# A branch-prefetch hint at the head of every engine loop of a graph network and expert layer

## The chip, the cores and the metric

The kernel runs on one core of a Trainium2 chip. The metric is the device time of one execution in microseconds (us), as the median of several runs. Engines are named as in the profile: PE (TensorE matmuls) and PEld (its weight loads), DVE (VectorE), ACT (ScalarE), POOL (GpSimd), SP (SyncE). A "q" behind an engine's name (DVEq, PEldq) marks what its sequencer does by itself: register arithmetic, branches, waits, DMA issues.

## The reference, cut to what matters

```python
# x: 16 batches of 512 nodes, 128 features; adj: 16 x 512 x 512; all float32
def gnn(x, adj, ...):                       # 5 layers
    A, h = (adj != 0), x
    for l in range(5):
        m = einsum('bnd,de->bne', h, weight[l])
        agg = einsum('bij,bid->bjd', A, m)
        h = gru_cell(agg, h, w_ih, w_hh, b_ih, b_hh)
    return h * mask[..., None]
def ffn(x, ...):                            # 16 experts, the best 2 of each row
    logits = x @ gate_w + gate_b
    vals, idx = top_k(logits, 2)
    moe = sum of softmax(vals) * (relu(x @ w1[idx] + b1[idx]) @ w2[idx] + b2[idx])
    return layernorm(x + moe) * gamma + beta
x = x + gnn(layernorm(x), adj, nodemask, ...)
x = x + ffn(layernorm(x), ...)
```

## The kernel before

Every engine has its own program, written out by hand with semaphores, in three stages that follow each other.

**Groups (stage 1, the graph network).** The 16 batches go in 8 groups of two. A group has 10 steps: 5 layers, each for both batches in turn. A step is a chain over the engines. PE sums the neighbours (`aggregate`, L603 and L606), ACT copies the sum into its high part (`split_agg`, L821), DVE makes the low part `agg_lo` (L1012), and PE then multiplies both parts by the fused weights (`mm3`, L576 to L578). ACT makes the gate `r_sb` (L873) from that, DVE multiplies by it (L1164) and adds up the candidate (L1179), ACT takes the tanh `n_sb` (L889), and DVE makes the new state (L1184, L1189, L1192). While DVE and ACT are at that, PE does the nine hidden-gate matmuls of the next step, which need POOL's low part of the state (L473). In between, DVE has the extra work of a table, such as adding the finished batch of the group before into `x1` (`post_x1`, L1020), which stands in step 0 and in step 9.

The function `groups` (L300) writes group 0 out, runs groups 1 to 6 as a loop (L305, 6 turns), and writes group 7 out again without a loop. PE, DVE, ACT and POOL each have that loop.

**Pairs (stage 2, the experts).** 72 pairs of 128-row tiles. `pairs` (L311) writes the first 12 out, runs 48 in a loop of 4 turns of 12 (L315), and writes the last 12 out. PE reads the experts' numbers into registers (`values_load`, L323) at the head of a turn and after every second pair.

**Batches (stage 3).** The sum and the last norm, 16 batches. `batches` (L331) has a loop of 2 turns of 4 (L336), on all five engines.

SP has three loops besides: the loads of the adjacency (L374, 7 turns of two loads), and two for the expert rows (L404 and L410, 2 turns each).

A loop turn has in the built program, waits and register instructions included and a matmul counted once: in groups 400 instructions on PE (340 of them matmuls, each of which is a weight load and a matmul on the chip), 309 on DVE, 147 on ACT, 56 on POOL; in pairs 497, 114, 76 and 86. The loop is closed by a compare-and-branch, whose target is the loop's first instruction. On DVE seven instructions stand between the head of the groups loop and the first of L1020.

Of the kernel before, what the change touches and what calls it, by code (L numbers as in the profile page):

```python
# [29 lines left out]
def build(nc, x, adj, nodemask, weight, w_ih, w_hh, b_ih, b_hh, gate_w, gate_b, w1, b1, w2, b2, gamma, beta, out):  # L30
    B, N, D = x.shape
    L = weight.shape[0]
    E, _, F = w1.shape
    K = 2
    C = N // P
# [3 lines left out]
    G = B // S  # L39
# [4 lines left out]
    SLOTS = 12  # L44
    TILES += -TILES % (2 * SLOTS)
    PAIRS = TILES // 2

    EARLY = (K * (B - S) * N - E * (P - 1)) // P // (2 * SLOTS) * (2 * SLOTS)
# [8 lines left out]
    with ctx:  # L58
# [242 lines left out]
        def groups(eng, step):  # L301

            for k in range(ST):
                step(0, k, True, False)
            with eng.Fori(1, G - 1) as g:  # L305
                for k in range(ST):
                    step(g, k, False, False)
            for k in range(ST):
                step(G - 1, k, False, True)

        def pairs(eng, unit):  # L311

            for p in range(-2, SLOTS):
                unit(p, p, 0)
            with eng.Fori(1, PAIRS // SLOTS - 1) as i:  # L315
                for u in range(SLOTS):
                    unit(i * SLOTS + u, SLOTS + u, i)
            for p in range(PAIRS - SLOTS, PAIRS + 2):
                unit(p, p, PAIRS // SLOTS - 1)

        def map_values(eng, values, most):

            _, loaded = nc.values_load_multi_w_load_instructions(  # L323
                values, engines=[eng.engine], min_val=0, max_val=most, bass_reorder=False,
                skip_runtime_bounds_check_because="sums of counts from 0 on that the shapes bound, or clipped to these bounds on the chip")
            return loaded
# [4 lines left out]
        def batches(eng, unit):  # L331

            first, turns = RING + 1, (B - 3 - (RING + 1)) // RING
            for b in range(-3, first):
                unit(b, b)
            with eng.Fori(0, turns) as i:  # L336
                for q in range(RING):
                    unit(i * RING + (first + q), first + q)
            for b in range(first + turns * RING, B + 2):
                unit(b, b)  # L340
# [8 lines left out]
        def _(sp):  # L349
# [21 lines left out]
                sp.wait_ge(experts_split, i - 1)  # L371
                sp.dma_start(raw[i % 2][:, :].rearrange("p (a b) -> p a b", a=src.shape[1]), src).then_inc(loaded_raw[i % 2], 16)

            with sp.Fori(1, G) as g:  # L374
                for s in range(S):
                    sp.wait_ge(edges_ready[s], g)
                    sp.dma_start(adj_raw[s][:, :, :], adj[bass.ds(g * S + s, 1), :, :].rearrange("b (c p) j -> p (b c) j", p=P)).then_inc(loaded_adj[s], 16)
# [6 lines left out]
            def load_slots(i, reused):  # L384
                for u in range(SLOTS):
                    if not reused and u == 2:
                        place_biases(sp, b2_parts, F, D)
                    if not reused and u == SLOTS - 2:
                        sp.wait_ge(t_done, G * ST)
                    if reused:  # L390
                        sp.wait_ge(res_sent[u], i * 2 * 16)
                    for j, row in enumerate(tile_values(sp, i * (2 * SLOTS) + (2 * u + MAP_ROWS), 2, E * REGION)):
                        sp.dma_start(slot[u][:, j, :], dispatched[bass.ds(row, P), :]).then_inc(slot_loaded[u], 16)
                    if isinstance(i, int) and i == 1 and u >= SLOTS - E // 2:
                        if u == SLOTS - E // 2:
                            sp.wait_ge(map_ready, 2)
                        pad_regions(2 * (u - (SLOTS - E // 2)))
# [3 lines left out]
                sp.wait_ge(row_sent[s], (G - 1) * C * K * 16)  # L401
            load_slots(0, False)
            load_slots(1, True)
            with sp.Fori(2, EARLY // (2 * SLOTS)) as i:  # L404
                load_slots(i, True)
            sp.wait_ge(map_ready, 3)
            sp.wait_ge(padded, (E + 1) * 16)
            for s in range(S):
                sp.wait_ge(row_sent[s], G * C * K * 16)
            with sp.Fori(EARLY // (2 * SLOTS), PAIRS // SLOTS) as i:  # L410
                load_slots(i, True)

            for u in range(SLOTS):
# [5 lines left out]
            def move(b, static):  # L419
# [6 lines left out]
                if static >= 2:  # L426
                    q = (static - 2) % RING
                    sp.wait_ge(final_ready, b - 1)
                    sp.dma_start(out_rows[:, bass.ds((b - 2) * C, C), :], final[q]).then_inc(final_stored[q], 16)

            batches(sp, move)
            for q in range(RING):
                sp.wait_ge(final_stored[q], B // RING * 16)

        @block.gpsimd
        def _(pool):
# [89 lines left out]
            for s in range(S):  # L526
                low_part(s, s)
            groups(pool, step)

            pool.wait_ge(z_done, G * ST)  # L530
# [13 lines left out]
            def send_results(p, static, turn):  # L544
# [10 lines left out]
                if static in LAST_SEND:  # L555
                    send_rows(G - 1, *LAST_SEND[static])

            pairs(pool, send_results)
            for u in range(SLOTS):
                pool.wait_ge(res_sent[u], PAIRS // SLOTS * 2 * 16)  # L560

            def norms(b, static):
                if 0 <= static < B:
                    rstd_of(b, norm3_ready, norm3[static % RING], power3_ready, rstd3_ready)
                if 0 <= static + 1 < B:
                    q = (static + 1) % RING
                    pool.tensor_tensor(x_beta[q], x1[:, bass.ds((b + 1) * C, C), :], beta_sb[:, None, :].to_broadcast([P, C, D]), ALU.add).then_inc(x_beta_ready, 1)

            batches(pool, norms)  # L570

        @block.tensor
        def _(pe):
# [137 lines left out]
            hidden_gates(0, 0)  # L711

            groups(pe, step)
            pe.wait_ge(x1_ready, G * S - 1)
            for half in range(2):
# [16 lines left out]
            def unit(p, static, turn):  # L732
# [53 lines left out]
                if down:  # L786
# [12 lines left out]
                    last.then_inc(down_done, 1)  # L799

            pairs(pe, unit)

            def add_up(b, static):

                if 0 <= static < B:
# [7 lines left out]
                    pe.matmul(ps_y[q][:, :], lhsT=ident[:, :], rhs=y1[q], start=False, stop=True).then_inc(y_ready, 1)  # L814

            batches(pe, add_up)

        @block.scalar
        def _(act):
# [96 lines left out]
            act.wait_ge(bias_ready, 1)  # L916
            split_agg(0)
            groups(act, step)
            place_biases(act, b1_parts, 0, F)
            post_norm(G - 1, 0)  # L920

            def unit(p, static, turn):
# [19 lines left out]
                if static in LAST_COPY:  # L943
                    post_copy(G - 1, LAST_COPY[static])

            pairs(act, unit)

# [20 lines left out]
        def _(dve):  # L969
# [146 lines left out]
            def extras(g, k, at, first, last):  # L1116

                for work in VECTOR_WORK.get((k, at), []):
                    name, _, n = work.partition(" ")
                    n = int(n or 0)  # L1120
                    if name == "x1":
                        if not (first and k == 0):
                            post_x1(*((g, 0) if k else (g - 1, 1)))
                    elif name == "edges":
                        if not last:
                            s, half = divmod(n, 2)
                            if half == 0:
                                v.wait_ge(loaded_adj[s], (g + 2) * 16)
                                v.wait_ge(agg_done, g * ST + ST - S + s + 1)
                            made = make_edges(g + 1, s, slice(half * C // 2, (half + 1) * C // 2))  # L1130
                            if half:
                                made.then_inc(edges_ready[s], 1)
                    elif name.startswith("prep"):
                        if not last:
                            (prep_stats if name == "prep_stats" else prep_moments)(g + 1, n)
                    elif not first:
                        if name == "logits":
                            post_dest(g - 1, n)
                        if name in PARTS:
                            post_gate(g - 1, n, PARTS.index(name))  # L1140
                        else:
                            (post_stats if name == "post_stats" else post_moments)(g - 1, n)
# [173 lines left out]
```

## Time and profile before

| | us |
|---|---|
| runs | 917.93, 919.96, 920.1 |
| median of the runs | 919.96 |
| span of the profiled execution, first to last instruction | 918.1 |
| PE busy | 828.7 (90%) |
| DVE busy | 745.5 (81%) |
| ACT busy | 547.3 (60%) |
| POOL busy | 521.7 (57%) |

The page shows the profiled execution's own time as its span alone, 918.1 us; no time around it is shown. The three runs beside it lie between 0.2 us under and 2.0 us above that. Busy leaves out register, branch, wait and DMA-issuing instructions. By time, the groups take the first 612 us or so, the pairs end at about 840 us, and the batches take what is left. The granted clock is a mean over a stretch: 1.00 is 2.4 GHz throughout, and a stretch at half of it ran at 1.2 GHz.

### The profile page before, as it was taken

The page shows a single profiled execution, that of the slowest core. Times are in us where ns is not written, and L with a number is a line of the kernel's source. Part 1 is how long each engine was busy: PE and PEld are TensorE (multiplying, and loading weights), DVE is VectorE, ACT ScalarE, POOL GpSimd, SP SyncE. Part 2 cuts the span into 40 slices and gives each one's busy share as a digit, 9 for nine tenths or more (in the row PEclk, how much of TensorE's full clock was granted, in tenths as well). Part 3 has the DMA queues.
Part 4 walks back from the last instruction along what each step waited for, and adds up shares of the span by engine and source line. Part 5 has one row for each costly group of instructions (what it writes and reads, how often), then busy time and mean ns, then how long its engine had stood idle before and what let it go on. Part 6 is the DMA issues. An engine that isn't in the chain of part 4 may idle for free.

```text
span 918.1 us, 17888 instructions
## 1 busy us (share of the span) xinstructions
PE 828.7 (90%) x4642; PEld 675.5 (74%) x4643; DVE 745.5 (81%) x2437; ACT 547.3 (60%) x1096; POOL 521.7 (57%) x570
## 2 busy tenths in 40 slices
PE   6988999899999999999989999949979999995873
PEld 4666887687777778778768778739879999995331
DVE  5889989789799888978978988976865777774697
ACT  5665776585675676667567667535443455454584
POOL 3355328335535634823832742662878888887596
PEclk9999999999999999999999999979998999998897
DMA  9424101300300200210220100012334333320773
GB/s 294 116 70 149 58 1 37 104 0 26 113 0 20 89 30 12 81 47 3 70 67 0 35 12 1 30 43 69 91 102 115 101 100 101 91 72 24 219 224 105
DMA packets 77199, 67.09 MB, mean 73 GB/s; under 512 B 8833, under 2 KB 63021, under 8 KB 77132
## 3 DMA queue, kind: packets, MB, share of 16 engines
q1 hardware_dynamic: 68272, 49.39, 18.5%
q0 software_dynamic: 8704, 16.93, 5.2%
q14 instruction: 49, 0.40, 0.1%
q8 instruction: 18, 0.29, 0.1%
q10 hardware_dynamic: 156, 0.07, 0.0%
HBM read 44.07 MB, written 23.28 MB: 73 GB/s over the span
## 4 chain that ended last, share of the span: by engine, by line
PE 28%; issue 24%; POOL 21%; DVE 18%; ACT 3%; SPq 3%; DMA 2%; DVEq 0%; POOLq 0%; ACTq 0%
POOL dispatched L489 11%; POOL halves L473 6%; PE bank L797 4%; DVE d_sb L1184 3%; PE bank L576 3%; PE bank L759 2%; PE bank L578 2%; PE bank L577 2%; DVE t_sb L1179 2%; PE bank L747 2%; POOL norm L466 2%; SPq L362 2%; DVE norm L1290 2%; POOL result L552 2%; PE bank L749 1%
## 5 line engine op out<-in xcount | busy, mean ns | idle before, releaser
L473 POOL TENSOR_TENSOR halves<-h,halves 128x512 fp32r<-128x512 f32 x80 | 103.4, 1292 | 256.4 <-ACT halves L821 255.7
L489 POOL DMA_INDIRECT dispatched<-payload,slots x128 | 137.1, 1071 | 35.1 <-issue 35.1
L873 ACT ACTIVATE r_sb<-bank,bias_rz 128x512 f32<-128x512 f32 x80 | 54.8, 685 | 141.4 <-PE bank L578 141.4
L929 ACT ACTIVATE adj_raw<-bank 128x512 f32<-128x512 f32 x72 | 43.0, 598 | 107.7 <-PE bank L750 107.7
L576 PE MATMUL bank<-halves,w_hh_hi 128*128 128x512 f32 x240 | 95.6, 398 | 9.5 <-POOL halves L473 9.5
L821 ACT ACTIVATE halves<-bank 128x256 fp32r<-128x256 f32 (+1 forms) x188 | 93.0, 515 | 11.1 <-PE bank L769 8.8
L578 PE MATMUL bank<-halves,w_hh_hi 128*128 128x512 f32 x240 | 95.0, 396 | 0.0
L577 PE MATMUL bank<-halves,w_hh_lo 128*128 128x512 f32 x240 | 94.8, 395 | 0.0
L603 PE MATMUL bank<-edges_all,halves 128*128 128x512 f32 x320 | 89.9, 403 | 0.0
L606 PE MATMUL bank<-edges_all,halves 128*128 128x512 f32 x320 | 87.2, 394 | 0.4 <-DVE halves L1174 0.4
L889 ACT ACTIVATE n_sb<-t_sb,cols 128x256 f32<-128x256 f32 x160 | 72.6, 502 | 22.9 <-DVE t_sb L1179 20.3
L1164 DVE SCALAR_TENSOR_TENSOR t_sb<-bank,cols,r_sb 128x512 f32<-128x512 f32 x80 | 59.8, 747 | 29.9 <-ACT r_sb L873 29.5
L821 ACT ACTIVATE agg_hi<-bank 128x512 fp32r<-128x512 f32 x116 | 69.1, 595 | 21.9 <-PE bank L606 18.8
L576 PE MATMUL bank<-agg_lo,w_fused_hi 128*128 128x512 f32 x160 | 65.4, 408 | 16.7 <-DVE agg_lo L1012 16.7
L1184 DVE TENSOR_TENSOR d_sb<-h,n_sb 128x256 f32<-128x256 f32 x160 | 75.5, 509 | 4.9 <-ACT n_sb L889 4.2
L466 POOL TENSOR_TENSOR norm<-norm,exponent 128x4 f32<-128x4 f32 x48 | 56.0, 1168 | 40.2 <-DVE norm L989 28.7
L606 PEld LDWEIGHTS bank<-edges_all,halves 128*128 128x128 f32 x320 | 59.5, 188 | 16.0 <-DVE halves L1174 2.9
L1012 DVE TENSOR_TENSOR agg_lo<-bank,agg_hi 128x512 fp32r<-128x512 f32 x80 | 54.9, 687 | 17.6 <-ACT agg_hi L821 16.9
L603 PEld LDWEIGHTS bank<-edges_all,halves 128*128 128x128 f32 x320 | 58.4, 189 | 12.0
L577 PE MATMUL bank<-agg_hi,w_fused_lo 128*128 128x512 f32 x160 | 63.5, 397 | 0.0
L578 PE MATMUL bank<-agg_hi,w_fused_hi 128*128 128x512 f32 x160 | 63.5, 397 | 0.0
L576 PEld LDWEIGHTS bank<-halves,w_hh_hi 128*128 128x128 f32 x240 | 45.1, 188 | 23.1 <-POOL halves L473 12.2
(218 smaller groups left out, 2449.4 us busy)
## 6 DMA issues: line engine op xcount, KB each, us to landing
adj_raw<-in_adj SPq DMA_DIRECT2D x16, 1024.0 KB, 5.2
edges_all<-result SPq DMA_DIRECT2D x32, 256.0 KB, 3.1
adj_raw<-dispatched SPq DMA_DIRECT2D x120, 65.0 KB, 1.9
payload<-in_L_ffn_w SPq DMA_DIRECT2D x8, 512.0 KB, 3.6
out_x<-adj_raw SPq DMA_DIRECT2D x16, 256.0 KB, 2.2
dispatched<-payload,slots POOLq DMA_INDIRECT x128
h<-dispatched SPq DMA_DIRECT2D x24, 65.0 KB
dispatched<-pad SPq DMA_DIRECT2D x17, 65.0 KB
```

The costliest lines, as they stand in the source:

```text
L466: pool.tensor_tensor(norm[:, :, 1], norm[:, :, 1], exponent[:, :], ALU.pow).then_inc(powered, 1)
L473: pool.tensor_tensor(h_lo[s], h[s][:, :], h_hi[s].bitcast(FP32), ALU.subtract).then_inc(h_lo_ready, 1)
L489: pool.indirect_dma_start(out=dispatched[:, :], out_offset=bass.IndirectOffsetOnAxis(ap=slots[s][:, c * K + k:c * K + k + 1], axis=0), in_ ...
L576: pe.matmul(ps, lhsT=w_hi, rhs=v_lo, start=start, stop=False)
L577: pe.matmul(ps, lhsT=w_lo, rhs=v_hi, start=False, stop=False)
L578: return pe.matmul(ps, lhsT=w_hi, rhs=v_hi, start=False, stop=stop)
L603: pe.matmul(ps_agg[:, :], lhsT=ht_hi[s][:, c, :], rhs=edges[s][:, c, :], start=(c == 0), stop=False)
L606: last = pe.matmul(ps_agg[:, :], lhsT=ht_lo[s][:, c, :], rhs=edges[s][:, c, :], start=False, stop=(c == C - 1))
L821: return act.activation(o, i, ACT.Copy)
L889: act.activation(n_sb[:, half], t_sb[:, half], ACT.Tanh, bias=cols[:, 2:3]).then_inc(n_ready, 1)
L1164: v.scalar_tensor_tensor(t_sb[:, :], ps_hn[:, :], cols[:, 5:6], r_sb[:, :], ALU.add, ALU.mult).then_inc(rh_done, 1)
L1184: v.tensor_tensor(d_sb[:, half], h[s][:, half], n_sb[:, half], ALU.subtract).then_inc(d_ready, 1)
```

## The change

```diff
-            with eng.Fori(1, G - 1) as g:
+            with nc.Fori(1, G - 1, engines=[eng.engine], hint_back_edge=True) as g:
                 for k in range(ST):
                     step(g, k, False, False)
...
-            with eng.Fori(1, PAIRS // SLOTS - 1) as i:
+            with nc.Fori(1, PAIRS // SLOTS - 1, engines=[eng.engine], hint_back_edge=True) as i:
...
-            with eng.Fori(0, turns) as i:
+            with nc.Fori(0, turns, engines=[eng.engine], hint_back_edge=True) as i:
...
-            with sp.Fori(1, G) as g:
+            with nc.Fori(1, G, engines=[sp.engine], hint_back_edge=True) as g:
...
-            with sp.Fori(2, EARLY // (2 * SLOTS)) as i:
+            with nc.Fori(2, EARLY // (2 * SLOTS), engines=[sp.engine], hint_back_edge=True) as i:
...
-            with sp.Fori(EARLY // (2 * SLOTS), PAIRS // SLOTS) as i:
+            with nc.Fori(EARLY // (2 * SLOTS), PAIRS // SLOTS, engines=[sp.engine], hint_back_edge=True) as i:
```

On DVE, at the head of the groups loop, the program reads so (`ISA` is the register work of the loop's index; the row above is the entry into the loop):

```order
@@ -108,4 +108,5 @@
 L973 TENSOR_SCALAR edges_all<-adj_raw 128x1024
 L305 UNCONDITIONAL_BRANCH
+L305 BRANCH_PREFETCH_HINT
 L305 ISA
 L1164 SCALAR_TENSOR_TENSOR t_sb<-bank,cols,r_sb 128x512
```

The hint is the first instruction of every turn, and what stood there is one place later. On PE, at the head of the pairs loop, where the read of the experts' numbers follows:

```order
@@ -1106,4 +1107,5 @@
 L798 MATMUL bank<-w_parts,agg_lo 128x128
 L315 UNCONDITIONAL_BRANCH
+L315 BRANCH_PREFETCH_HINT
 L315 ISA
 L323 TENSOR_LOAD xn
```

The same one row is added at every other loop head. In a run the hints are executed 12 times on each of PE, DVE, ACT and POOL (6 turns, 4 and 2) and 13 times on SP.

## Rows read from the trace of the kernel before

**Rows 1.** The page, busy time, share of the span and instructions of each engine.

```profile
PE 828.7 (90%) x4642; PEld 675.5 (74%) x4643; DVE 745.5 (81%) x2437; ACT 547.3 (60%) x1096; POOL 521.7 (57%) x570
```

**Rows 2.** All waits: engine, line, releaser: us in total, times, longest us.

```profile
DVE t_sb L1164 <- ACT r_sb L873: 29.5, 47, 2.0
...
DVE x L1020 <- issue: 13.5, 5, 2.8
```

**Rows 3.** Line 305: engine, operation, count: duration in ns, minimum, median, maximum; starts.

```profile
L305 ACTq COMPARE_BRANCH  x6: 40/45/54, 167.3 to 536.5; - x6
...
L305 PEldq COMPARE_BRANCH  x6: 76/210/242, 168.1 to 537.3; - x6
```

**Rows 4.** The same line on DVE alone, one back edge (243 to 247 us).

```profile
L305 DVEq COMPARE_BRANCH  x1: 63/63/63, 243.8 to 243.8; - x1
L305 DVEq FUSED_REGOPS  x1: 63/63/63, 246.6 to 246.6; - x1
```

**Rows 5.** DVE in time behind it: start, us, line, operation, [idle before <-releaser].

```profile
246.91 0.75 DVE L1164 SCALAR_TENSOR_TENSOR t_sb<-bank,cols,r_sb 128x512 f32<-128x512 f32 x1 [1.99 <-ACT r_sb L873]
...
248.22 0.68 DVE L1179 TENSOR_TENSOR t_sb<-bank,t_sb 128x512 f32<-128x512 f32 x1
251.50 1.12 DVE L1020 SCALAR_TENSOR_TENSOR x<-bank,cols,x 128x128 f32 x4 [2.60 <-issue]
...
253.21 0.68 DVE L1012 TENSOR_TENSOR agg_lo<-bank,agg_hi 128x512 fp32r<-128x512 f32 x1
```

**Rows 6.** DVE in time, same work in the loop's first turn (group 1).

```profile
101.73 0.68 DVE L1179 TENSOR_TENSOR t_sb<-bank,t_sb 128x512 f32<-128x512 f32 x1
102.33 1.12 DVE L1020 SCALAR_TENSOR_TENSOR x<-bank,cols,x 128x128 f32 x4
```

**Rows 7.** DVE in time, same work in group 7, written out behind the loop.

```profile
541.00 0.75 DVE L1164 SCALAR_TENSOR_TENSOR t_sb<-bank,cols,r_sb 128x512 f32<-128x512 f32 x1 [1.99 <-ACT r_sb L873]
...
542.87 1.11 DVE L1020 SCALAR_TENSOR_TENSOR x<-bank,cols,x 128x128 f32<-128x128 f32 x4
```

**Rows 8.** DMA queues, one turn of groups (243 to 317 us): packets, MB, share.

```profile
q14 instruction: 5, 0.04, 0.2%
```

**Rows 9.** DMA queues, back edges of pairs (713.5 to 800 us).

```profile
q14 instruction: 1, 0.01, 0.0%
```

**Rows 10.** PE in time, step 0 of group 3, around DVE's late `agg_lo`.

```profile
251.99 0.40 PE L578 MATMUL bank<-halves,w_hh_hi 128*128 128x512 f32 x1
253.95 0.50 PE L576 MATMUL bank<-agg_lo,w_fused_hi 128*128 128x512 f32 x1 [1.56 <-DVE agg_lo L1012]
```

**Rows 11.** PE in time, first fused matmul of groups 1 (steps 0, 1), 2, 3 and 7.

```profile
98.81 0.39 PE L576 MATMUL bank<-agg_lo,w_fused_hi 128*128 128x512 f32 x1
...
105.72 0.40 PE L576 MATMUL bank<-agg_lo,w_fused_hi 128*128 128x512 f32 x1
...
170.18 0.39 PE L576 MATMUL bank<-agg_lo,w_fused_hi 128*128 128x512 f32 x1
...
245.28 0.40 PE L576 MATMUL bank<-agg_lo,w_fused_hi 128*128 128x512 f32 x1
...
539.38 0.40 PE L576 MATMUL bank<-agg_lo,w_fused_hi 128*128 128x512 f32 x1
```

**Rows 12.** Stretch 179.1 to 187.3 us: busy us of each engine, PEclk (granted clock), DMA share, GB/s.

```profile
179.10:187.30 8.20, 8.20 (x31) 6.46 (x32) 6.71 (x25) 5.22 (x10) 2.77 (x3) 0.79 0.00 0
```

**Rows 13.** Lines 315 and 323, PE's sequencer at the head of the pairs loop.

```profile
L315 PEldq FUSED_REGOPS  x4: 83/86/88, 658.0 to 768.3; - x4
...
L323 PEldq TENSOR_LOAD <-xn x37: 426/592/774, 618.3 to 833.7; - x37
```

**Rows 14.** PE in time at one back edge of pairs.

```profile
735.79 0.22 PE L798 MATMUL bank<-w_parts,agg_lo 128*128 x1
736.08 0.38 PE L747 MATMUL bank<-edges_all,two_rows 128*128 x1
736.30 0.28 PE L748 MATMUL bank<-w_hi,halves 128*128 x1
```

## The prediction, made before the changed kernel was run

> **What bounds the kernel now.** The page's busy shares come first: PE is busy for 828.7 us of 918.1 [rows 1], so an engine's delay costs time only where PE ends up waiting for it. A hint at a loop head can save time only where a loop closes, so I looked for what each engine loses there.
>
> The branches themselves are cheap. The view of line 305 gives 45 ns for one on ACT and 210 ns on PE, whose sequencer runs ahead of its matmuls [rows 3]. What matters is how long after the branch the next instruction runs. On DVE, in the groups loop, the branch starts at 243.8 us and lasts 63 ns, and the loop's first instruction runs at 246.6 [rows 4]: some 2.7 us in which the sequencer does nothing, though that instruction needs no result of another engine. All five back edges of this loop show it on DVE. I found no such gap on ACT, POOL, PE or SP, nor in the pairs loop.
>
> It is a fetch of instructions. In one turn of groups the DMA view counts 5 packets of the instruction queue, 0.04 MB, so about 8 KB each [rows 8]; over the three back edges of pairs it counts one [rows 9]. The loop that fetches every turn is the one that has the gap, and DVE's body there is the longest beside PE's.
>
> A second stall follows in the same turn, and the waits view is where a reader finds it: `x` at L1020 waits on "issue" 5 times for 13.5 us in all, where "issue" means that nothing in the profile holds it back [rows 2]. In time: L1179 starts at 248.22 and lasts 0.68, and L1020 starts only at 251.50, after 2.60 us of idleness [rows 5]. Two places in the same run have the same instructions without a taken branch ahead. In the loop's first turn L1020 follows L1179 at 0.60 us, with no idleness [rows 6]; in group 7, written out behind the loop, it isn't late either [rows 7]. So the next piece of the body too has to be fetched on demand, seven instructions behind the loop head.
>
> **What the two stalls cost.** The first costs nothing now: DVE's next work, L1164, waits for ACT's `r_sb` in any case and is idle for 1.99 us by that name [rows 5]. Group 7, which no branch precedes, waits the same 1.99 us there [rows 7]. The second is on the path. L1020 late makes `agg_lo` late (253.21 to 253.89 [rows 5]), and PE, whose last hidden-gate matmul started at 251.99, begins the fused matmuls at 253.95 after 1.56 us idle [rows 10].
>
> Its full price is read from whole turns, by PE's first fused matmul of each group [rows 11]. Group 1, without a stall, takes 170.18 - 98.81 = 71.37 us. Groups 3 to 6 take 539.38 - 245.28 = 294.10, or 73.53 each: 2.16 us more, 8.62 in all. Step 0 alone shows most of it: 253.95 - 245.28 = 8.67 us [rows 10, 11] against 105.72 - 98.81 = 6.91 in group 1 [rows 11], 1.76 more. Group 2 takes 245.28 - 170.18 = 75.10 us, 3.73 more. In it the granted clock was 0.79 from 179.1 to 187.3 us [rows 12], part of it at 1.2 instead of 2.4 GHz, after PE had sat idle for DVE. I count 2.16 of the 3.73 as the stall and leave out the other 1.57, since the other four groups idled just as long without it. The sum of what can be had is 5 x 2.16 = 10.8 us.
>
> **The change, part by part.** *DVE, groups.* If the hint brings the loop's first block in while the last one still runs, DVE goes on right behind the branch, at about 244 us, and waits for `r_sb` until 246.9 as now. The following block then has from 244 until about 248.3, when L1179 has started, to arrive; a demand fetch took about 2.7 us [rows 4], so it is there in time. The five stalls go: -10.8 us. What is late next is PE itself: 2.60 us sooner `agg_lo` would be ready at 253.89 - 2.60 = 251.29, while PE's hidden-gate matmuls last to 251.99 + 0.40 = 252.39 [rows 5, 10]. That is why only some 2 of the 2.6 us come back.
>
> *DVE's first stall* going: 0, covered by ACT's `r_sb`. If that cover were gone, up to 2.7 us a turn would show.
>
> *ACT, POOL, SP, and PE in groups:* their loops show no gap, so nothing is saved. Their hints cost one instruction a turn. ACT and POOL wait for others behind a back edge, and PE's sequencer has matmuls queued, so 0.
>
> *PE in pairs.* Here the sequencer isn't ahead: behind the back edge the first matmul starts 0.29 us after the one before it and the next after 0.22 [rows 14], while register work and a table read of 592 ns run [rows 13]. An added instruction shows in full. The trace of before has no hint, so its price is bounded: nothing below, the 592 ns of the table read above. It is nearest to the 86 ns of the register instruction at the same head [rows 13], and I take that: 4 turns x 0.09 = 0.35 us, at most 4 x 0.6 = 2.4. With two turns of batches on DVE at the same price it is about 0.5 us.
>
> *Code shift.* One instruction more per loop moves all that follows by one place. I take 0.
>
> Sum: -10.8 + 0.5 = -10.3 us on the profiled execution's 918.1 us span, so 907.8. That span lies 1.9 us under the median of the runs, 919.96; from the median it is **909.6 us**. For this case alone the bounds are 919.96 - 5 x 1.56 + 2.4 = 914.6, if only PE's visible idleness returns and the hint is dear, and 919.96 - 5 x 2.16 - 1.57 = 907.6, if the clock's 1.57 us returns too and hints are free.
>
> **Rivals.** *A: the hint fetches nothing that helps.* At the loop head the block it names is the one just running; if the hint acts at once, the block is pushed out later in the turn as now. Or the first block comes in time and the second is still fetched on demand, so that only the covered stall goes. For it: the two stalls are separate fetches, and only the first is at the branch's target. Against it: the second block is late only in turns that begin with the first stall. Time: 919.96 + 0.5 = 920.5, and 922.4 with dear hints.
> The Trainium skill, "Runtime: NRT & Kernel Launch", section "Instruction fetch mechanics", speaks for A: it says that prefetch is purely sequential and that a taken branch out of the resident window forces a DMA fetch before execution goes on. The second half agrees with the 2.7 us gap behind DVE's branch; by the first half nothing would be fetched ahead and the time would stay at 919.96 us. The same section gives most engines room for 512 instructions, by which DVE's 309 could stay resident; the five packets in a turn say otherwise, and the packets decide.
>
> *B: the target comes instead of the code behind the loop.* Then the five stalls go, but each loop's last turn, where the branch isn't taken, leaves the following code to a demand fetch. DVE would lose about 2.2 us once and PE, which has no slack, at least 2.7 us behind each of groups and pairs: 909.6 + 2.2 + 5.4 = 917.2. For it: a prediction of "taken" is wrong once per loop. Against it: between branch and block end there is mostly time to fetch.
>
> *C, slower: the target is fetched again although it is resident, and pushes out a block that is still needed.* Loops that fit today would then miss as DVE does. It decides on PE: there each miss shows nearly in full, at 2.7 us (DVE's price, PE's own not being in the trace), at up to five back edges in groups and three in pairs: 919.96 + 8 x 2.7 = 941.6. Already one miss a back edge in pairs alone gives 928. It turns the sign once PE's misses outnumber four, since they then outweigh the 10.3 us. For it: nothing in the trace shows what a hint does to a loop that fits. Against it: a block that is present need not be fetched.
>
> **How the numbers follow.** Forecast 0.60, A 0.23, B 0.06, C 0.11. Within 0.3% is within 2.8 us of 919.96, about what a measurement of this kernel can tell from no change. The forecast lies wholly on the faster side, and B on its edge, half and half: faster 0.63. A with nearly all its prices, and half of B: same 0.25. C and the rest of A: slower 0.12. The range runs from 906.5, 1.1 under the forecast's lower bound for the spread of runs, to 921.0, which takes in A at its likely price; above it lie C and A with dear hints, some 0.14. Since it spans two outcomes, the forecast's own range is 907.6 to 914.6.
>
> **What would show it.** Right: on DVE the gap between L305's branch and the next instruction is under 0.5 us; the "issue" wait of L1020 falls from 13.5 us to near 0; groups 2 to 6 take about 71.4 us each by PE's first fused matmul. Wrong by A: L1020 still waits 5 times for about 2.6 us. By B: "issue" waits of 2 to 4 us just behind the loops. By C: more instruction packets than before and idle PE in the pairs loop. Dear hints: wider gaps behind PE's L315.

## The result and the profile after

The changed kernel takes **905.52 us** (median of 4 runs, 905.14 to 905.86) where the kernel before took 919.54 in the same set of runs; the ratio is 0.9848, with a 95% interval of 0.9825 to 0.9872. The forecast was 909.6 and its range began at 906.5: the sign and the place were right, the gain was larger than the range allowed, by 1.0 us.

The page of the changed kernel, busy shares and the queues that carry instructions (packets, MB, share), first:

```profile
span 902.7 us, 17949 instructions
...
PE 822.2 (91%) x4642; PEld 674.7 (75%) x4643; DVE 743.0 (82%) x2437; ACT 546.7 (61%) x1096; POOL 518.7 (57%) x570
...
q8 instruction: 18, 0.29, 0.1%
q14 instruction: 21, 0.17, 0.1%
```

PE does the same 4642 matmuls in 15.4 us less [rows 1]. On q14, the queue on which DVE's instructions come, 21 packets are left; the page of before has

```profile
q14 instruction: 49, 0.40, 0.1%
```

Of the 28 that are gone, 25 are the five of each of the loop's turns 2 to 6.

DVE at the back edge that closes group 2, line 305 in the changed kernel (duration in ns, minimum, median, maximum; start in us):

```profile
L305 DVEq COMPARE_BRANCH  x1: 68/68/68, 239.3 to 239.3; - x1
L305 DVEq BRANCH_PREFETCH_HINT  x1: 39/39/39, 239.6 to 239.6; - x1
L305 DVEq FUSED_REGOPS  x1: 63/63/63, 239.6 to 239.6; - x1
```

The next instruction starts 0.3 us after the branch, where it started 2.8 us after it [rows 4]. The hint itself takes 39 ns. DVE in time behind it, the changed kernel:

```profile
242.43 0.75 DVE L1164 SCALAR_TENSOR_TENSOR t_sb<-bank,cols,r_sb 128x512 f32<-128x512 f32 x1 [1.98 <-ACT r_sb L873]
...
243.74 0.68 DVE L1179 TENSOR_TENSOR t_sb<-bank,t_sb 128x512 f32<-128x512 f32 x1
244.34 1.12 DVE L1020 SCALAR_TENSOR_TENSOR x<-bank,cols,x 128x128 f32 x4
...
246.46 0.69 DVE L1012 TENSOR_TENSOR agg_lo<-bank,agg_hi 128x512 fp32r<-128x512 f32 x1 [0.33 <-ACT agg_hi L821]
```

L1164 waits 1.98 us for `r_sb`, as it did [rows 5]: the first stall was covered and still is. L1020 follows L1179 at 0.60 us with no idleness, where 2.60 us of "issue" stood [rows 5]; in the changed kernel's waits that line is gone. `agg_lo` now waits 0.33 us for ACT and is there when PE comes to it, which goes from its last hidden-gate matmul to the first fused one without idleness, where it had sat idle for 1.56 us [rows 10]:

```profile
247.49 0.40 PE L578 MATMUL bank<-halves,w_hh_hi 128*128 128x512 f32 x1
247.73 0.39 PE L576 MATMUL bank<-agg_lo,w_fused_hi 128*128 128x512 f32 x1
```

PE's waits for `agg_lo` halve; before, the waits view gave 16.7 us in 13 waits for this pair, and in the changed kernel it gives

```profile
PE bank L576 <- DVE agg_lo L1012: 8.0, 7, 1.6
```

PE's first fused matmul of groups 2, 3 and 7, the changed kernel:

```profile
169.45 0.39 PE L576 MATMUL bank<-agg_lo,w_fused_hi 128*128 128x512 f32 x1
...
240.81 0.39 PE L576 MATMUL bank<-agg_lo,w_fused_hi 128*128 128x512 f32 x1
...
526.32 0.40 PE L576 MATMUL bank<-agg_lo,w_fused_hi 128*128 128x512 f32 x1
```

Group 2 takes 71.36 us and groups 3 to 6 take 285.51, or 71.38 each: every turn is now as short as group 1 was. The five turns took 369.20 us [rows 11] and take 356.87, which is 12.33 of the 15.4 us by which the two spans differ. The other 3.1 us lie ahead of the groups and behind them (the pairs took 213.39 us before and take 211.42, from the first edge matmul, L747, of the first pair to that of the last); the repeats below show that they vary from one execution to the next.

One thing was not foreseen. The queues over the loop's turns 2 to 6, all of them, in the changed kernel (168 to 525 us):

```profile
q1 hardware_dynamic: 4752, 9.44, 7.8%
q0 software_dynamic: 2560, 5.33, 4.5%
```

There is no instruction queue in the list. The hint did not bring the five packets of a turn [rows 8] earlier; it made them needless.

### The profile page after: what moved, and what is told of

The parts are those of the page before. It is cut to its first block, busy times and chain, and to the rows that moved or that the text cites. A ratio compares the mean times of both kernels' runs of the same rounds, so it can differ in the third digit from the quotient of the medians.

```text
span 902.7 us, 17949 instructions
## 1 busy us (share of the span) xinstructions
PE 822.2 (91%) x4642; PEld 674.7 (75%) x4643; DVE 743.0 (82%) x2437; ACT 546.7 (61%) x1096; POOL 518.7 (57%) x570
## 4 chain that ended last, share of the span: by engine, by line
PE 31%; issue 23%; POOL 21%; DVE 15%; ACT 3%; SPq 3%; DMA 2%; POOLq 0%; ACTq 0%; DVEq 0%
POOL dispatched L489 11%; POOL halves L473 6%; PE bank L797 4%; PE bank L576 3%; PE bank L578 3%; PE bank L577 3%; DVE d_sb L1184 3%; PE bank L759 2%; POOL norm L466 2%; PE bank L606 2%; PE bank L747 2%; PE bank L603 2%; SPq L362 2%; DMA dispatched<-payload,slots 2%; DVE t_sb L1179 2%
## 5 line engine op out<-in xcount | busy, mean ns | idle before, releaser
L1164 DVE SCALAR_TENSOR_TENSOR t_sb<-bank,cols,r_sb 128x512 f32<-128x512 f32 x80 | 60.0, 750 | 30.1 <-ACT r_sb L873 29.4
```

Source lines behind the costliest of these rows:

```text
L1164: v.scalar_tensor_tensor(t_sb[:, :], ps_hn[:, :], cols[:, 5:6], r_sb[:, :], ALU.add, ALU.mult).then_inc(rh_done, 1)
```

## The experiments

### Which of the hints, e1 and e2

e1 has the hint on DVE's groups loop alone, e2 has all the others.

```diff
-            with eng.Fori(1, G - 1) as g:
+            with nc.Fori(1, G - 1, engines=[eng.engine], hint_back_edge=eng.engine == mybir.EngineType.DVE) as g:
```

In e2 the comparison is `!=`, and the other loops are as in the change. There are six such loops in the source, not seven: three that several engines share, and three on SP.

> The hint on one loop alone, DVE's groups loop. Theory: the whole gain comes from the fetch stalls of that loop, so 905.5 us within 1 us, with groups 2 to 6 at 71.4 us each, and the 2.0 us by which the changed kernel's pairs were shorter are chance. Rival: the other hints give part of it (the pairs stage was 211.4 instead of 213.4 us), so 907.5 to 908.5 us. Second rival, from the prediction: the hints on PE's pairs loop cost something, so this one is 0.3 to 0.5 us faster than the changed kernel.

> Every hint of the change except the one on DVE's groups loop. Theory: as before, 919.5 us within 0.5, L1020 still waits 5 times for 13.5 us, and a turn still fetches five packets. Rival: the other hints give 2 us, so 917.5 us. Rival by cost: 0.3 to 0.5 us above the kernel before.

e1 took 906.44 us (904.62 to 907.22; ratio 0.9859, 0.9835 to 0.9882), its groups 71.37 to 71.43 us each. e2 took 918.09 us beside 917.76 for the kernel before (ratio 1.0003, 0.9987 to 1.0018), with 5 packets in a turn and this line among its waits:

```profile
DVE x L1020 <- issue: 13.3, 5, 2.9
```

So the gain is one hint's, on one loop of one engine. What the others are worth or cost lies within e2's interval, some 1.5 us to either side, which can't tell the 0.5 us of the sum from nothing. Rival C's refetching does not occur in any of the loops that fit: no instruction queue counts more packets than before (q8 has 18 before, with all hints and in e2; q14 has 49 before and 46 in e2).

### Fetching, or the place of the code, e4, e3 and e5

A hint also adds an instruction. e4 puts a small memset at the head in its place.

```diff
             with eng.Fori(1, G - 1) as g:
+                if eng.engine == mybir.EngineType.DVE:
+                    eng.memset(held[:, :], 0.0)
```

> No hint; a memset of one column stands at the head of DVE's groups loop instead (a memset takes 59 ns in the profile), so that the body is shifted by one place as the hint shifts it. Theory: the shift does nothing, 919.5 us within 0.5, with L1020 waiting as before or the stall one instruction earlier. Rival: it is the shift of the code against the fetch blocks that saves the time, so 905.5 us.

e4 took 926.03 us (922.2 to 926.86), ratio 1.008 (1.0059 to 1.0101): slower. DVE in time behind one back edge of e4:

```profile
246.85 0.06 DVE L305 MEMSET held<- 128x1 f32 x1 [2.06 <-issue]
246.94 0.75 DVE L1164 SCALAR_TENSOR_TENSOR t_sb<-bank,cols,r_sb 128x512 f32<-128x512 f32 x1
...
250.98 0.69 DVE L1179 TENSOR_TENSOR t_sb<-bank,t_sb 128x512 f32<-128x512 f32 x1 [2.69 <-issue]
251.59 1.12 DVE L1020 SCALAR_TENSOR_TENSOR x<-bank,cols,x 128x128 f32 x4
```

The second stall moved by one instruction, from L1020 to L1179. It sits at a fixed number of instructions behind the head, so at a boundary between pieces of code, and a shift by one place doesn't remove it. ACT's `n_sb` waits for L1179, yet the stall by itself is hardly dearer there: the one turn at full clock took 73.70 us, where groups 3 to 6 took 73.53 on average before. The other four took 74.99 to 75.60, each with 3.4 us at 1.2 GHz in it, which e8 below takes up. The profile is of e4's shortest run, 922.2 us; its other three, 925.85 to 926.86, had a lower mean granted clock, 0.965 against 0.970. Neither theory had a time as long as this.

e3 and e5 have no hint and set the head's place instead. `head_slot` counts the head's place among instructions, with a boundary every 128: at 0 the loop starts on a boundary, at 100 it starts 28 instructions ahead of one. e4's stall and the numbers below agree with 7 instructions for the kernel before.

```diff
-            with eng.Fori(1, G - 1) as g:
+            with nc.Fori(1, G - 1, engines=[eng.engine], head_slot={eng.engine: 0} if eng.engine == mybir.EngineType.DVE else None) as g:
```

e5 has 100 in place of 0.

> No hint at all; DVE's groups loop is placed so that its first instruction is the first of a fetch block. DVE's 317 recorded instructions of a turn then lie in three blocks of 128 (the packets of 8192 bytes hold 128 instructions of 64 bytes), and no longer in four (7 + 128 + 128 + 54). Theory: four blocks stay resident; four of the body and the next one ahead are five, one too many, while three and the next fit. So no packet in a turn, no stall, and 905.5 to 906.5 us without a hint. Rival: any body of more than 256 instructions has to be fetched anew in each turn, so the stalls stay, the second one 128 instructions behind the head, and the time is between 910 and 920 us.

> No hint anywhere; only the place of DVE's groups loop in its fetch blocks is changed, so that 28 instructions of the body stand ahead of the first block boundary instead of 7. The body still spans four blocks. Theory (four blocks of the body and the one behind them don't fit together, three and one do): five packets of the instruction queue in every turn as before the change, the gap behind the back edge as before (some 2.7 us, covered by r_sb), and the second stall no longer at L1020 but some 28 instructions behind the head, among the BN_STATS of L978 at the end of step 0. What it costs there depends on the slack of the normalisation that follows; 907 to 920 us. Rival (any chosen place of the head is as good as a hint): no packets in the loop, no stall, 905 to 907 us.

e3 took 906.73 us (906.27 to 907.12; ratio 0.9868, 0.9848 to 0.9888): the change's gain without any hint. Behind its first turn the instruction queues are empty as well. The trace records 317 instructions of DVE in a turn: the program's 309, of which the eight of L1055 show as two each. They fill three pieces of 128 when they start on a boundary; starting 7 ahead of one they touch four (7, 128, 128, 54). Three and the piece behind the loop stay, four and the piece behind it do not. That is room for four pieces, or 512 instructions; the Trainium skill, "Runtime: NRT & Kernel Launch", section "Instruction fetch mechanics", gives most engines just that. The prediction held the five packets against this figure, and was wrong to: it is the placing that makes 317 instructions and the piece behind them need more than 512 places.

e5 took 906.09 us (904.33 to 907.14; ratio 0.987, 0.9849 to 0.9891), and this is the more telling one. One turn of e5, the instruction queue:

```profile
q14 instruction: 5, 0.04, 0.2%
```

and DVE in time behind its back edge:

```profile
246.28 0.69 DVE L1012 TENSOR_TENSOR agg_lo<-bank,agg_hi 128x512 fp32r<-128x512 f32 x1 [0.35 <-ACT agg_hi L821]
...
247.56 0.75 DVE L1192 TENSOR_TENSOR h<-n_sb,d_sb 128x256 f32<-128x256 f32 x2
248.24 0.29 DVE L978 BATCH_NORM_STATS2 stat<-x 128x6 f32 x1
```

All five fetches stay, and the time is as good. The packet for the second piece leaves at 244.97 us, and L978's register work, the first of that piece, runs at 247.69, 0.13 us after the L1192 ahead of it has started. In e3, which fetches nothing there, it runs 0.14 us after it. Meanwhile DVE carries out what stands ahead of the boundary, L1020 to L1192, until 248.31, and L978 starts at 248.24 with no idleness. So the fetch is over by the time the sequencer comes to its piece, and costs nothing; the expectation, which put 907 us as the least, had left out the work that stands ahead of the boundary.

### Where the hint must stand, e6 and e7

For these the loop on DVE is written out with its register and branch, and the hint is ahead of step 9 or step 5 instead of at the head.

```diff
-                for k in range(ST):
-                    step(g, k, False, False)
+                for k in range(ST):
+                    place = eng.mark_branch_hint_location() if k == 9 else k and place
+                    step(g, k, False, False)
+                nc.regs_alu(at, at, 1, op=ALU.add)
+                eng.br_lt(at, G - 1, on_true="late_loop", on_false="late_end").branch_hint(place)
```

> The hint stands only in DVE's groups loop, and not at its head but ahead of step 9, the last, which lies in the body's fourth block. Theory (the hint must be known before the last block is entered, because it replaces the fetch of the block behind the loop): the loop's first block is already pushed out, five packets a turn stay, the back edge and L1020 wait as in the kernel before, 917 to 920 us. Rival (the hint is carried out when it is met, and fetches its target then, some 7 us ahead of the branch): packets in every turn, but no gap behind the branch; L1020 then waits for 'issue' either not at all, 905 to 908 us, if the block behind the first one is fetched from the jump on, or as before if it is not, 917 to 920 us.

> The same with the hint ahead of step 5, which lies in the body's third block, before the fourth is entered. Theory (known before the last block is entered is enough): no packets in the loop's turns, groups 2 to 6 at 71.4 us each, 905 to 907.5 us, as with the hint at the head. Rival (the hint works only from the head, or only fetches a block that has been pushed out): packets in every turn; 905 to 908 us if they come early enough, 917 to 920 us if not.

e7 took 905.58 us (904.34 to 907.07) and e6 906.46 (905.0 to 909.88), both without a packet behind the first turn. For e6 that fits neither expectation: a late hint should have left packets of one kind or another. Something else had changed with the hint. Line 305 on DVE where the loop is entered, in the kernel before:

```profile
L305 DVEq MOVE  x1: 44/44/44, 99.0 to 99.0; - x1
L305 DVEq FUSED_REGOPS  x1: 55/55/55, 99.0 to 99.0; - x1
```

and in the changed kernel:

```profile
L305 DVEq MOVE  x1: 51/51/51, 98.5 to 98.5; - x1
L305 DVEq BRANCH_PREFETCH_HINT  x1: 56/56/56, 99.3 to 99.3; - x1
```

Where 0.03 us passed, 0.76 us pass now without a recorded instruction; e1 has 0.73 and e6 as much. And the boundary behind L1179 is not where it was. L1017 and L1020 in the first turn, sequencer only, the kernel before:

```profile
L1017 DVEq FUSED_REGOPS  x1: 78/78/78, 101.3 to 101.3; - x1
...
L1020 DVEq FUSED_REGOPS  x5: 65/93/124, 101.8 to 102.6; - x5
```

and e6, which has the same instructions there and meets its hint only 60 us later:

```profile
L1017 DVEq FUSED_REGOPS  x1: 78/78/78, 101.3 to 101.3; - x1
...
L1020 DVEq FUSED_REGOPS  x5: 65/93/124, 101.4 to 102.2; - x5
```

The pause of 0.4 us at the boundary is missing in e6, as it is in e3 with its head at 0. The packets of the first turn agree: e6 fetches the piece behind the loop between 150 and 155 us, as e3 does, the kernel before between 155.5 and 159. In e7, whose hint is met earlier, and in the changed kernel that packet is missing, and behind the loop, in group 7, DVE then waits for this piece. The waits view of the changed kernel has a line that neither the kernel before nor e3 and e6 have; e1, e7 and the repeat of the changed kernel, e11, have it too:

```profile
DVE norm_all L1029 <- issue: 1.2, 1, 1.2
```

In the trace 66 instructions stand between the loop's last and this one. With the 318 of the last turn, hint included, that makes 384 from the head, three pieces of 128 to the instruction: the head lies on a boundary. In these kernels a loop whose branch is hinted thus starts on one, without being told to. What moves it these runs don't show. So the change does two things to DVE's loop, and e6's gain is that of the move.

### The hint without the move, e9, e10 and e12

A head at 111 starts 17 instructions ahead of a boundary, which cuts off the last of the four L1020, ahead of `agg_lo`. e9 is this without a hint, e10 with the hint at the head, e12 with the hint ahead of step 9, in the body's last piece.

```diff
-            with eng.Fori(1, G - 1) as g:
+            with nc.Fori(1, G - 1, engines=[eng.engine], hint_back_edge=eng.engine == mybir.EngineType.DVE, head_slot={eng.engine: 111} if eng.engine == mybir.EngineType.DVE else None) as g:
```

e9 leaves out `hint_back_edge`. e12 is e6 with the same place for its head:

```diff
-                nc.br("late_loop", engines=[eng.engine])
+                eng.addr_align(256, offset=111, max_nops=0); nc.br("late_loop", engines=[eng.engine])
```

> No hint; DVE's groups loop starts 17 instructions ahead of a block boundary, which then lies ahead of the last of the four L1020 and of agg_lo. The question is whether the change's gain is the hint's fetching or the place to which a hinted loop's head is moved: in all kernels with a hint, 0.7 us pass unrecorded between the register move ahead of the loop and its first instruction, and the pause at the boundary behind L1179 is missing already in the first turn. This run is the control. Both theories: five packets a turn, the last L1020 and agg_lo some 2 us late in groups 2 to 6, PE idle for 1 to 1.8 us there; 5 to 11 us above the changed kernel, so 911 to 917 us.

> The same with the hint at the loop's head, which now stays where it is (17 instructions ahead of a boundary, too far to be moved onto it), so the body lies in four blocks with and without the hint. Theory H (the hint itself keeps the loop's code in: known ahead of the last block, it takes the place of the fetch of the block behind the loop): no packets within the loop from the second turn on, no stall, 905 to 907.5 us. Theory P (only the place of the head counts, the hint fetches nothing that helps): five packets a turn and the stall as in the control, 911 to 917 us.

> Head of DVE's groups loop 17 instructions ahead of a boundary as in the control e9, and the only hint ahead of step 9, which lies in the body's last block; the packet for the block behind the loop left before that in the control. Theory S (the hint helps only by taking the place of that fetch): it comes too late, so in every turn the packet for the block behind the loop, those at the back edge and the stall at the last L1020 stay, 911 to 913.5 us as the control. Theory F (the hint fetches its target when it is met): a packet right behind the hint, no gap behind the branch; the block behind the first is then either still asked for on demand, 911 to 913.5 us, or at the jump, 905 to 908 us.

e9 took 911.5 us (910.75 to 913.46; ratio 0.9924, 0.9897 to 0.9952). DVE in e9 behind a back edge, and below it the queue over that turn:

```profile
246.15 0.86 DVE L1020 SCALAR_TENSOR_TENSOR x<-bank,cols,x 128x128 f32 x3
248.56 0.35 DVE L1020 SCALAR_TENSOR_TENSOR x<-bank,cols,x 128x128 f32 x1 [1.54 <-issue]
```

```profile
q14 instruction: 5, 0.04, 0.2%
```

The stall is where the boundary was put. e10 took 906.56 us (906.25 to 907.14; ratio 0.9875, 0.9848 to 0.9902). Its DVE at the same place:

```profile
244.10 1.11 DVE L1020 SCALAR_TENSOR_TENSOR x<-bank,cols,x 128x128 f32 x4
245.13 0.75 DVE L1184 TENSOR_TENSOR d_sb<-h,n_sb 128x256 f32<-128x256 f32 x2
```

and its queues over turns 2 to 6 (169 to 525 us):

```profile
q1 hardware_dynamic: 4752, 9.44, 7.9%
q0 software_dynamic: 2560, 5.33, 4.5%
```

With the same four pieces and the same boundary, the hint removes all five packets and the stall: theory H. The head did not move in e10: like e9 it enters the loop by a recorded branch, 0.1 us behind the MOVE, and in its first turn the pause at the boundary, 0.46 us, stands among the L1020, one instruction earlier than in e9, as the added hint has it. It also fetches nothing ahead, since no packet takes the place of the five. In e9 the piece behind the loop is fetched in the first turn already, between 155.5 and 159 us. In e10 that packet is missing. The piece behind the loop isn't fetched, so nothing is pushed out.

e12 took 912.96 us (910.57 to 914.2; ratio 0.9934, 0.9911 to 0.9956), like e9. Its L1020 in one turn, and the queue:

```profile
248.30 0.35 DVE L1020 SCALAR_TENSOR_TENSOR x<-bank,cols,x 128x128 f32 x1 [1.55 <-issue]
```

```profile
q14 instruction: 5, 0.04, 0.2%
```

The packet for the piece behind the loop left at 230.74 us, the hint came at 234.11, and the first piece was fetched only behind the branch, at 241.90. A hint that comes after that packet brings nothing, although its target had been pushed out and 6.7 us were left to fetch it. It works only by what it prevents: theory S.

### The two kernels again, e8 and e11

> The kernel before, unchanged, in a second profiled execution. Theory: the five stalls of L1020 (13 to 14 us by 'issue') and groups 3 to 6 at 73.2 to 73.6 us belong to the kernel and come again; group 2 is longer again by some 1.5 us, since the low clock at about 180 us follows PE's idleness there. What the spans of pairs and batches differed by between the first profiles of the two kernels (some 2.5 us) is chance, so pairs here fall anywhere from 210.5 to 213.5 us. Rival: these 2.5 us belong to the hints, and the pairs here take 212.5 to 213.5 us as they did before. Time within 0.3% of the kernel before.

> The changed kernel, unchanged, in a second profiled execution: groups 2 to 6 at 71.4 us each and no packets within the loop again; the spans of pairs and batches fall anywhere within what the other kernels show (pairs 210.5 to 213.5 us). Time 905 to 907 us.

e8, the kernel before, took 917.63 us (914.73 to 922.26, 12 runs), e11, the changed one, 905.46 (903.81 to 906.39; ratio to the kernel before 0.9861, 0.9836 to 0.9885). PE's first fused matmuls of groups 2 to 7 in e8:

```profile
169.97 0.39 PE L576 MATMUL bank<-agg_lo,w_fused_hi 128*128 128x512 f32 x1
...
244.97 0.39 PE L576 MATMUL bank<-agg_lo,w_fused_hi 128*128 128x512 f32 x1
...
318.32 0.39 PE L576 MATMUL bank<-agg_lo,w_fused_hi 128*128 128x512 f32 x1
...
391.67 0.39 PE L576 MATMUL bank<-agg_lo,w_fused_hi 128*128 128x512 f32 x1
...
466.71 0.40 PE L576 MATMUL bank<-agg_lo,w_fused_hi 128*128 128x512 f32 x1
...
541.86 0.40 PE L576 MATMUL bank<-agg_lo,w_fused_hi 128*128 128x512 f32 x1
```

and PE in three stretches of the same execution (busy us and count, PEclk, DMA share, GB/s):

```profile
179.86:183.27 3.41, 3.41 (x12) 0.50 0.00 0
401.72:405.14 3.42, 3.42 (x11) 0.50 0.00 0
476.82:480.23 3.41, 3.41 (x12) 0.50 0.00 0
```

Groups 3 and 4 take 73.35 us, groups 2, 5 and 6 take 75.00, 75.04 and 75.15, where the expectation had group 2 alone. In step 1 of each of the longer ones PE runs at 1.2 GHz for 3.4 us; half of that, 1.7 us, is what they are longer by. In the first execution of the kernel before this befell one turn of five [rows 12], in e2 one, in e4 four. In the kernels without a stall in front of `agg_lo` (the changed one twice, e1, e3, e5, e6, e7, e10) it befell none. Neither did it in e9 and e12, where PE sat idle ahead of step 0's fused matmuls for 0.5 to 0.9 us instead of 1.4 and more. So it goes with the long stall and comes in some turns: five stalls cost 12.3 us in the first execution of before and 371.89 - 5 x 71.38 = 15.0 in e8. The time follows the clock over e8's twelve runs as well: the four at a mean granted clock of 0.969 or 0.970 took 920.71 to 922.26 us, the three at 0.977 took 914.73 to 916.49.

The pairs took 210.87 us in e8 and 210.11 in e11, measured as above; the other kernels lie between 209.5 and 213.6, with the hint and without. The kernel before alone varies by 2.5 us (213.39 and 210.87), so the 2 us that pairs differed by at first can't be put down to the hints.

## Why the prediction was right, and where its sum failed

The place of the loss and its mechanism, a fetch on demand in every turn, were right; how the hint removes it was not. Two terms of the sum were mis-sized: the clock's share of the stall, which was left out, and the time from which the sum was taken. Either alone would have left the result within the range; together they put it 1.0 us below.

**The two stalls and their prices.** Right. The waits view and the first turn without a branch [rows 2, 6] gave the place, and every turn now takes 71.4 us, the length that group 1 had been read to predict [rows 11]. The first stall was covered by `r_sb`, and its end gave nothing. What is late next was to be PE itself, and it is: PE goes from hidden-gate to fused matmuls without idleness (247.49 and 247.73 us, above).

**The clock's share.** This is the step that failed first, by the words "leave out the other 1.57, since the other four groups idled just as long without it". That idleness which lowers the clock in one turn doesn't in another made the loss irregular, but not foreign to the stall. It went with the stall, in every kernel that lost it. The groups gave back 12.33 us, not 10.8. Nor was the idleness quite the same: ahead of step 0's fused matmuls PE sat idle for 1.84 us in group 2 and for 1.56 to 1.73 in the others, and in e8 for 1.75 to 1.89 in the turns with the low clock and 1.47 and 1.50 in those without. Its length alone does not decide, since a turn of e2 with 1.93 us kept its clock; what does stays open.

**The hints' own cost.** +0.5 us was taken, and no run resolves it (905.52 and 905.46 us with all hints, 906.44 with one; e2 above). A hint on PE at the head of the pairs loop takes 31 to 36 ns, less than half of the 86 that were taken from the register instruction [rows 13]. It does show at the place that was named: from the start of the last matmul ahead of the back edge to that of the first behind it pass 0.41 to 0.46 us in the changed kernel and 0.28 to 0.41 before (0.29 in [rows 14]). But a turn of the pairs is no longer for it, 33.3 to 33.4 us in both.

**The starting point.** This is the other term that failed. The sum was set against 919.96 us, a median of three runs. In the later sets the kernel before had medians of 917.6 to 918.8, from 9 to 17 runs each, so the start stood 1.2 to 2.3 us high. Together: 1.57 and 0.5 and 1.2 to 2.3 make 3.3 to 4.4 us, and 4.1 lie between 909.6 and 905.52. The forecast's own lower bound, 907.6, took the first two in; what put the result below 906.5 was the third, for which the range had 1.1 us.

**How the hint works.** Wrong, without harm to the sum, which is luck: the five stalls go either way. The forecast had the first piece brought in while the last one ran, and the second fetched behind the branch in time. Nothing is brought in. The hint, met ahead of the last piece, takes the place of the fetch of the piece behind the loop, so that nothing of the loop is pushed out (e10, e12).

**"Code shift ... I take 0."** Also wrong in what it supposed. A shift by one place cost 8 us in e4. DVE's groups loop moved by seven places, onto a boundary, and by e3 this alone gives the whole gain. In the changed kernel both effects are there and either would do. Nothing divides the gain between them, and it would be wrong to credit the hint's fetching alone.

**The rivals.** A fell: no wait of L1020 on "issue" is left. Its ground was what the Trainium skill, "Runtime: NRT & Kernel Launch", section "Instruction fetch mechanics", says, that prefetch is purely sequential. That the kernel before fetches the piece behind the loop in every turn agrees with it, but the rule doesn't know the hint: e10 leaves out a sequential fetch that e9 makes. B had the mechanism, the piece behind the loop giving way, but not the price. With the head on a boundary the body's last piece holds the first 66 instructions behind the loop too, so group 6, whose turn leaves the loop, takes 71.39 us and step 0 of group 7 6.9, as in the turns that stay. The demand fetch comes at the 67th, L1029, once: 1.2 us of DVE, and the step behind it takes 7.84 us where it took 7.68 before. C did not occur (e2); by its own figures four misses on PE, 10.8 us, would already have turned the sign.

## What to carry to other kernels

Where the first instructions behind a back edge wait on "issue" in every turn, count the packets of the instruction queue in a turn: a loop can be fetched anew each time although it is smaller than the room, because it starts badly. Here starting it on a boundary (e3), or the hint (e10), or moving the boundary to where DVE has work enough ahead of it (e5), each gave the same 11 to 12 us; one added instruction at the head cost 8, in which the clock has a part. A loop without packets in its turns gains nothing from a hint, and a hint must stand ahead of the body's last piece.

## What the hardware showed unexpectedly

- A fetch on demand holds DVE's sequencer for 2.4 us (e9, e12: from the end of the instruction ahead of the boundary to the next), but costs the kernel between nothing (e5) and, with the clock, 3.6 us a turn (e4), by the work ahead of it and who waits.
- With four pieces of the body and the one behind it, all five are fetched in each turn; with one piece less, none. There is nothing in between.
- A hint that comes too late is as good as none, even with its target pushed out and 6.7 us to spare (e12).
- With its head moved, a hinted loop is entered 0.7 us later (0.76 us between two recorded instructions instead of 0.03). Here DVE waits for `r_sb` there, and group 1 takes 71.41 us with it and 71.37 without.
